# Router logits computed as four column groups and turned by VectorE, with the hand-over from attention to experts reordered

### Which function is being tuned?

```python
def attention(query, key, value, Wq, Wk, Wv, Wo, bo):
    q, k, v = heads(query @ Wq.T), heads(key @ Wk.T), heads(value @ Wv.T)
    w = softmax(einsum('bqhd,bkhd->bhqk', q, k) / 8 + causal + mask)
    return einsum('bhqk,bkhd->bqhd', w, v).reshape(batch, seq, -1) @ Wo.T + bo

def moe(x):
    shared = silu(x @ ws_gate) * (x @ ws_up) @ ws_down
    scores = sigmoid(x @ gate_w.T)                  # logits: 16 per token
    topk_w, topk_idx = top_k(scores, 2)
    topk_w = 2.5 * topk_w / (topk_w.sum(-1) + 1e-20)
    route = zeros((T, 16)).at[arange(T)[:, None], topk_idx].set(topk_w)
    g, u = einsum('th,ehm->etm', x, w_gate), einsum('th,ehm->etm', x, w_up)
    eo = einsum('etm,emh->eth', silu(g) * u, w_down)
    return einsum('te,eth->th', route, eo) + shared

x = x + attention(layernorm(x), ctx, ctx, ...)
x = x + moe(layernorm(x))
```

### Which lines change?

1. Logits: before, a matmul had 128 tokens as its stationary side and the 16 gate columns as its moving side. After, the gate weights, padded to 32 columns, are the stationary side, 128 tokens stream, and the four tiles of a quad go to the four column groups of 32. The result (32 rows of each tile by 128 tokens) is turned by one VectorE transpose in 32x32 blocks within the same PSUM bank.
2. Routing: the four TensorE transposes and ScalarE's copy are gone. VectorE turns the routing weights in one 128x128 transpose (32x32 blocks), and SyncE stores them with four DMAs of 16 rows.
3. Last group: quad 0's transposes are gone with that; the second tile's probability product takes other banks and waits for one copy of ScalarE; the transposes of the attention result come behind it; quad 0's gate products of blocks 0 and 1 come ahead of its up products, each with its own waits; GpSimd makes the high part of the up weights (before: ScalarE) and the low part of the first x2 ahead of its normalisations, and the low part of the gate weights one frame earlier; VectorE finishes quad 0's routing behind all of its subtractions.

```diff
@@ -58,7 +59,7 @@
         last_score_bank = [bank[4], bank[6]]
-        last_pv_bank = [[bank[3], bank[0], bank[1], bank[2]], bank[3:7]]
+        last_pv_bank = [[bank[3], bank[0], bank[1], bank[2]], [bank[7], bank[4], bank[5], bank[6]]]
         score_bank = bank[5:7]
...
         first_key_bank = [bank[4], bank[7], bank[0], bank[1]]
@@ -103,7 +104,7 @@
         bo_col = sb("bo_col", [P, 1])
-        gw_t = sb("gw_t", [P, EXPERTS])
+        gw_t = sb("gw_t", [P, HALF])
         wait_cell = sb("wait_cell", [P, 1])
...
         wq_sum = sb("wq_sum", [P, 4])
@@ -164,14 +165,14 @@
         pt_hi, pt_lo = hid_hi[:, 0:3], hid_lo[:, 0:3]
-        route_f = xt[:].rearrange("p a (k t) -> p (a k) t", t=P)
-        route_fill = route_f[:, :, EXPERTS:P]
+        route_flat, route_t = [xt[:].rearrange("p a t -> p (a t)")[:, P * k:P * k + P] for k in range(2)]
+        route_f = route_flat.rearrange("p (k e) -> p k e", e=HALF)
+        route_fill = route_f[:, :, EXPERTS:HALF]
         wd_fill = [wd_hi[MID:P, 8, :].bitcast(F32), wd_lo[MID:P, 8, :].bitcast(F32)]
...
         xn2 = probs[:, 0].rearrange("p h k -> p (h k)")[:, 0:QT].rearrange("p (n d) -> p n d", n=4)
-        route_t = probs[:, 1].rearrange("p h k -> p (h k)")[0:EXPERTS, 0:QT]
         x2_bank, route_bank = bank[6], bank[5]
...
         beside = lambda b, at, width: b[:, at:at + 4 * width].rearrange("p (t e) -> p t e", e=width)
@@ -212,13 +213,13 @@
         attn_done, attn_copied, attn_turned, x2_made = sem("attn_done"), sem("attn_copied"), sem("attn_turned"), sem("x2_made")
-        ffn_hi_made, ffn_lo_made = sem("ffn_hi_made"), sem("ffn_lo_made")
+        ffn_hi_made, wu_hi_made, ffn_lo_made = sem("ffn_hi_made"), sem("wu_hi_made"), sem("ffn_lo_made")
         route_stored, spread_in = sem("route_stored"), [sem(f"spread_{n}_in") for n in range(8)]
...
         x2_f_made, x2_hi_made, x2_lo_made = sem("x2_f_made"), sem("x2_hi_made"), sem("x2_lo_made")
-        logit_done, logit_step, logit_made, silu_of_logit = sem("logit_done"), sem("logit_step"), sem("logit_made"), sem("silu_of_logit")
-        top_step, route_made, route_turned, route_copied = sem("top_step"), sem("route_made"), sem("route_turned"), sem("route_copied")
+        logit_done, logit_turned, logit_step, logit_made, silu_of_logit = sem("logit_done"), sem("logit_turned"), sem("logit_step"), sem("logit_made"), sem("silu_of_logit")
+        top_step, route_made, route_turned = sem("top_step"), sem("route_made"), sem("route_turned")
         fill_made, zero_made, route_filled = sem("fill_made"), sem("zero_made"), sem("route_filled")
...
         gate_done, up_done, silu_made, scaled = sem("gate_done"), sem("up_done"), sem("silu_made"), sem("scaled")
@@ -277,7 +278,7 @@
             sp.dma_start(bo_col[:], bo.rearrange("(d a) -> d a", a=1)).then_inc(small_in, 16)
-            sp.dma_start(gw_t[:], gate_t).then_inc(small_in, 16)
+            sp.dma_start(gw_t[:, 0:EXPERTS], gate_t).then_inc(small_in, 16)
 
...
             sp.dma_start(xall[:, 8:PAIRS, :], x[:, 8:PAIRS, :]).then_inc(x_late_in, 16)
@@ -298,8 +299,14 @@
 
+            def store_route(quad):
+                sp.wait_ge(route_turned, quad + 1)
+                for j in range(4):
+                    sp.dma_start(routes[bass.ds(quad, 1), :, j * P:(j + 1) * P].rearrange("q e t -> (q e) t"),
+                                 route_t[j * HALF:j * HALF + EXPERTS, :]).then_inc(route_stored, 16)
+
             def route_ready(quad):
-                sp.wait_ge(route_stored, 16 * (quad + 1))
+                sp.wait_ge(route_stored, 64 * (quad + 1))
 
...
                 for a in range(2):
@@ -312,6 +319,7 @@
             def quad_body(quad, first):
+                store_route(quad + 1)
                 route_ready(quad + 1)
...
                     if n == 7 and not first:
@@ -319,8 +327,7 @@
 
-            sp.wait_ge(route_copied, 1)
-            sp.dma_start(routes[0:1].rearrange("q e t -> (q e) t"), route_t).then_inc(route_stored, 16)
+            store_route(0)
             sp.wait_ge(ffn_lo_made, 2)
...
             for n in range(8):
@@ -351,13 +358,14 @@
             nc.gpsimd.memset(minus_half[:], -0.5).then_inc(zero_made, 1)
+            nc.gpsimd.memset(gw_t[:, EXPERTS:HALF], 0.0).then_inc(zero_made, 1)
             step(nc.gpsimd.memset(quarter_of[:], 1.0))
...
             pool.wait_ge(consts_made, 2)
-            pool.wait_ge(zero_made, 2)
+            pool.wait_ge(zero_made, 3)
 
...
                 step(nc.gpsimd.memset(tri_low[:], 0.0))
@@ -454,6 +462,8 @@
                 normalise(group, 1)
+                if last:
+                    weight_low(0)
                 pt_low(group, 1, 0)
...
                 if parity == 1:
@@ -463,20 +473,29 @@
                 shift(group, 1)
-                weight_low(0)
+                weight_high(1)
+                x2_low_first()
                 nc.gpsimd.memset(route_fill, 0.0).then_inc(route_filled, 1)
...
                 pt_low(group, 1, 1)
-                x2_low_first()
                 for k in range(1, 4):
...
 
+            def weight_high(k):
+                hi, lo, raw = ffn_parts[k]
+                pool.wait_ge(ffn_in[k], 16)
+                nc.gpsimd.tensor_tensor(hi, raw, zero_col[:].to_broadcast(list(raw.shape)), ALU.add
+                                        ).then_inc(wu_hi_made, 1)
+
             def weight_low(k):
                 hi, lo, raw = ffn_parts[k]
-                pool.wait_ge(ffn_hi_made, k + 1)
+                if k == 1:
+                    pool.wait_ge(wu_hi_made, 1)
+                else:
+                    pool.wait_ge(ffn_hi_made, max(k, 1))
                 nc.gpsimd.tensor_tensor(lo, raw, hi, ALU.subtract).then_inc(ffn_lo_made, 1)
...
             def x2_low_first():
@@ -628,16 +647,9 @@
                 for k in range(4):
-                    last = nc.tensor.matmul(into[:, k * EXPERTS:(k + 1) * EXPERTS], x2_f[:, k * P:(k + 1) * P],
-                                            gw_t[:], start=True, stop=True)
+                    last = nc.tensor.matmul(into[k * HALF:(k + 1) * HALF, 0:P], gw_t[:],
+                                            x2_f[:, k * P:(k + 1) * P], start=True, stop=True)
                 last.then_inc(logit_done, 1)
-
-            def turn_route(quad, into):
-                pe.wait_ge(route_made, quad + 1)
-                for k in range(4):
-                    last = nc.tensor.transpose(into[:, k * P:(k + 1) * P], route_f[:, k, :], ident[:])
-                last.then_inc(route_turned, 1)
-
 
...
                 pe.wait_ge(wk_in[half], 16)
@@ -748,16 +760,16 @@
                                      start=True, stop=True)
+                pe.wait_ge(zero_made, 3)
                 logits(0, bank[5])
...
                 probs_by_ctx(group, 1, 0, last_pv_bank[0])
-                turn_attn(group - 1, acc[:, GT:2 * GT])
-                pe.wait_ge(r_lo_made, 8 * group + 1)
+                pe.wait_ge(attn_copied, group)
                 pe.wait_ge(scores_copied, 2)
...
                 probs_by_ctx(group, 1, 1, last_pv_bank[1])
-                pe.wait_ge(r_lo_made, 8 * group + 3)
-                turn_route(0, bank[1])
+                pe.wait_ge(r_lo_made, 8 * group + 1)
+                turn_attn(group - 1, bank[3])
 
...
             frame(0, 1)
@@ -768,21 +780,21 @@
 
-            def gate_up(quad, odd, n, ahead=True):
+            def gate_up(quad, odd, n, parts=(True, True)):
 
...
                 if n == BLOCKS - 1:
-                    if ahead:
-                        pe.wait_ge(route_copied, quad + 2)
                     three(route_bank[:], wg_hi[:, n, :], wg_lo[:, n, :], hi, lo).then_inc(gate_done, 1)
...
                     pe.wait_ge(x2_lo_made, quad + 1)
-                at_least(pe, silu_made, bank_free if n != 1 else BLOCKS * quad - 1)
-                three(gate_bank[q][:], wg_hi[:, n, :], wg_lo[:, n, :], hi, lo).then_inc(gate_done, 1)
-                at_least(pe, prod_made, bank_free if n != 1 else BLOCKS * quad - 1)
-                three(up_bank[q][:], wu_hi[:, n, :], wu_lo[:, n, :], hi, lo).then_inc(up_done, 1)
+                if parts[0]:
+                    at_least(pe, silu_made, bank_free if n != 1 else BLOCKS * quad - 1)
+                    three(gate_bank[q][:], wg_hi[:, n, :], wg_lo[:, n, :], hi, lo).then_inc(gate_done, 1)
+                if parts[1]:
+                    at_least(pe, prod_made, bank_free if n != 1 else BLOCKS * quad - 1)
+                    three(up_bank[q][:], wu_hi[:, n, :], wu_lo[:, n, :], hi, lo).then_inc(up_done, 1)
 
...
                 if n == 0:
@@ -807,11 +819,19 @@
                     if first and n == 0:
+                        pe.wait_ge(ffn_lo_made, 1)
+                        pe.wait_ge(r_lo_made, 8 * GROUPS - 6)
+                        gate_up(quad, odd, 0, (True, False))
+                        pe.wait_ge(r_lo_made, 8 * GROUPS - 5)
+                        gate_up(quad, odd, 1, (True, False))
+                        pe.wait_ge(ffn_lo_made, 2)
```

(43 more changed lines are left out.)

### Where does the old version spend its time?

One profiled execution on the slowest core, in us unless ns is written; L12 is line 12 of the kernel. 1 busy time (PEld: TensorE's weight loads), 2 busy tenths in 40 slices (PEclk: granted clock), 3 DMA queues, 4 the chain that ended last, 5 costly groups with the idle time before them and its releaser, 6 DMA issues.

```text
span 480.9 us, 11111 instructions
## 1 busy us (share of the span) xinstructions
PE 461.5 (96%) x3401; PEld 366.1 (76%) x3401; DVE 381.3 (79%) x917; ACT 323.7 (67%) x600; POOL 368.8 (77%) x377
## 2 busy tenths in 40 slices
PE   7989999999999999999999998799999999999995
PEld 4757688787788788778779757587878888888783
DVE  5598888888888988988988979668877777777753
ACT  3676866865866866776776888556766766666552
POOL 5369778878878878777877779578787877877792
PEclk9999999999999999999999999999999999999996
DMA  8041001001001101101100300233242524426241
GB/s 285 1 175 48 16 19 35 23 11 33 23 10 33 33 0 33 33 0 33 33 0 11 135 7 2 85 94 94 87 136 67 185 74 138 126 77 194 68 135 44
DMA packets 20750, 31.64 MB, mean 66 GB/s; under 512 B 3636, under 2 KB 9844, under 8 KB 20596
## 3 DMA queue, kind: packets, MB, share of 16 engines
q1 hardware_dynamic: 19856, 29.77, 19.5%
q10 hardware_dynamic: 868, 1.54, 0.9%
HBM read 28.95 MB, written 2.36 MB: 65 GB/s over the span
## 4 chain that ended last, share of the span: by engine, by line
PE 67%; POOL 13%; DVE 10%; issue 5%; ACT 3%; DMA 1%; POOLq 0%; ACTq 0%; DVEq 0%
PE bank L537 18%; PE bank L539 16%; PE bank L538 16%; PE bank L586 8%; PE bank L602 7%; POOL keys L500 7%; POOL hid_lo L505 2%; DVE keys L1393 1%; DVE hid_lo L1091 1%; DVE r_lo L1091 1%; POOL probs L410 1%; DMA keys<-in_wq 1%; ACT keys L1042 1%; PE bank L631 1%; POOL probs L418 1%
## 5 line engine op out<-in xcount | busy, mean ns | idle before, releaser
L500 POOL TENSOR_TENSOR keys<-keys 128x512 f32<-128x512 f32 x64 | 89.5, 1405 | 27.2 <-DVE keys L1393 25.4
L1091 DVE TENSOR_TENSOR r_lo<-bank,r_hi 128x512 fp32r<-128x512 f32 x128 | 84.3, 675 | 22.0 <-ACT r_hi L850 21.3
L432 POOL TENSOR_TENSOR hid_lo<-pt_raw,hid_hi 128x512 fp32r<-128x512 f32 x48 | 61.5, 1296 | 32.3 <-ACT hid_hi L850 32.3
L850 ACT ACTIVATE keys<-bank 128x512 f32<-128x512 f32 x128 | 75.1, 602 | 11.5 <-PE bank L539 4.3
L850 ACT ACTIVATE r_hi<-bank 128x512 fp32r<-128x512 f32 x128 | 69.0, 598 | 20.0 <-PE bank L602 20.0
L537 PE MATMUL bank<-ct_hi,m_hi 128*128 128x256 f32 x256 | 78.6, 307 | 2.1 <-issue 1.0
L537 PEld LDWEIGHTS bank<-ct_hi,m_hi 128*128 128x128 f32 x256 | 48.5, 190 | 34.1 <-issue 32.6
L537 PE MATMUL bank<-r_hi,b_hi 128*128 128x256 f32 x256 | 72.6, 284 | 0.6 <-DVE r_lo L1091 0.6
L538 PE MATMUL bank<-r_hi,b_lo 128*128 128x256 f32 x256 | 72.4, 283 | 0.0
L539 PE MATMUL bank<-r_lo,b_hi 128*128 128x256 f32 x256 | 72.4, 283 | 0.0
L538 PE MATMUL bank<-ct_hi,m_lo 128*128 128x256 f32 x256 | 72.3, 282 | 0.0
(11 more groups left out here) (157 smaller groups left out, 1123.9 us busy)
## 6 DMA issues: line engine op xcount, KB each, us to landing
keys<-routes SPq DMA_DIRECT2D x128, 128.0 KB, 2.9
ctr<-in_ctx_t SPq DMA_DIRECT2D x16, 128.0 KB, 2.2
xt<-in_x_t SPq DMA_DIRECT2D x16, 128.0 KB, 2.1
craw<-in_ctx SPq DMA_DIRECT2D x16, 128.0 KB, 2.1
out_x<-out_sb SPq DMA_DIRECT2D x8, 256.0 KB, 2.9
xall<-in_x SPq DMA_DIRECT2D x1, 1536.0 KB, 6.4
keys<-in_w_gate SPq DMA_DIRECT2D x1, 576.0 KB, 3.6
keys<-in_wq SPq DMA_DIRECT2D x2, 256.0 KB, 4.1
```

The source lines that it names most:

```text
L432: nc.gpsimd.tensor_tensor(turned_part(pt_lo, r, half), turned_part(pt_raw, r, half), turned_part(pt_hi, r, half), ALU.subtract).then_inc(p ...
L500: nc.gpsimd.tensor_tensor(at, at, ring[:, n, :], ALU.mult).then_inc(scaled, 1)
L850: copy = lambda dst, src: nc.scalar.activation(dst, src, ACT.Copy)
L1091: sub = lambda dst, a, b: nc.vector.tensor_tensor(dst, a, b, ALU.subtract)
```

### How fast was the old version?

| | |
|---|---|
| time, median of 3 | 482.95 us |
| profiled execution, its time / its span | 482.6 us / 480.9 us |
| TensorE (PE) busy, share of the span | 461.5 us, 96% |
| VectorE (DVE) | 381.3 us, 79% |
| GpSimd (POOL) | 368.8 us, 77% |
| ScalarE (ACT) | 323.7 us, 67% |
| TensorE busy from 293 to 308 us (last group, start of the experts) | 10.55 of 15.00 us |
| TensorE busy from 308 to 326 us | 17.96 of 18.00 us |
| TensorE busy from 460 us to the end | 14.91 of 20.90 us |
| mean granted TensorE clock | 0.992 |

### What did the forecast say?

The prediction took TensorE to bound the expert part. From 482.95 us it subtracted 5.8 us for TensorE work removed in seven quads and 2.2 us at the hand-over from attention, giving 475.0 us, range 472.0 to 479.0 us.

### Faster or slower?

Change in run time: -0.46%.

The changed kernel takes 480.77 us (median of 13 runs, 478.66 to 481.77) against 482.36 us before (13 runs beside them, 481.60 to 484.49): a ratio of 0.9954, 95% interval 0.9939 to 0.9969. It is faster by 1.6 us, where 8 us were forecast.

What follows compares the result with a forecast made beforehand.

Steps and rivals of the forecast that it cites:

- TensorE sets the time in the expert part, and what is taken off it moves the end as long as the other engines keep up: Expert part, 350 to 460 us: TensorE, busy 109.57 of 110.00 us, sets the time; work removed per quad moves the end.
- The transposes go (0.43 us) and the logits fall from 0.81 to 0.4 us: TensorE in seven quads preparing a next one: both blocks shrink, saving 0.8 to 0.85 us each, about 5.8 us.
- VectorE's two transposes per quad fit into its idle quarter: VectorE in quads preparing a next one: two added 128x128 transposes fit into its idle time.
- The hand-over from attention to the experts gains 2.2 us that last: Attention's end: the 2.4 us routing wait goes, normalisations about 1 us later give part of another gain back; 2.2 us lasts.
- The strongest way to the other side: Expert quads: VectorE's transposes and GpSimd's fuller last group cancel TensorE's saving, hand-over 1.5 us worse; about 484.5 us; slower 0.03.

### Why was the prediction wrong?

The prediction had the direction right and the size wrong: 475.0 us, 472 to 479, against 480.77 measured.

**TensorE sets the time in the expert part, and what is taken off it moves the end as long as the other engines keep up: this is the step that failed.** It was read from TensorE being busy for 109.57 of 110.00 us between 350 and 460 us, and VectorE and GpSimd for 81.39 and 89.16 us. TensorE did run its 20.02 us per quad without a gap; that the others had room to follow it faster was the error. A dense engine need not be the only bound. GpSimd's scalings, ScalarE's high parts and silus and VectorE's low parts and products release each other round a loop that takes 20.1 us per quad (from a quad's first scaling to the next one's: 20.09 us in one quad and 20.04 on the mean of four before, 20.12 us after), and TensorE had 20.02 us of work in a quad. The two bounds stood less than 0.1 us apart. The change took 0.88 us per quad off TensorE alone and left the loop as it was: the main cause of the missing gain is this loop. With 0.87 us of idle transposes put back on TensorE in each quad the kernel took 480.20 us, the same as without; with the loop cut, by making two of VectorE's subtractions per quad on 64 of 512 columns, it took 474.42 us, its quads 19.3 to 19.6 us. The same cut brought the kernel before from 482.44 to 478.29 us, but left its quads at TensorE's 20.02 us: there the loop set only the end.

**The transposes go (0.43 us) and the logits fall from 0.81 to 0.4 us.** Right: 0.43 us gone, 0.36 us for the logits. The seven quads times 0.83 us, 5.8 us, were a sum of TensorE's work and not of time; of them nothing arrived, as the time did not move when 0.87 us per quad were put back.

**VectorE's two transposes per quad fit into its idle quarter.** Right by the traces, for a sharper reason: they fall into time that VectorE spends waiting for GpSimd inside its next subtraction. Without them GpSimd's sequence kept 20.10 us per quad and ended 0.3 us earlier; the kernel took 479.03 us, a difference of 1.7 us that its clock at the end and the other set of runs blur. That GpSimd and VectorE are idle for 19 and 26% of that time did not mean slack: the idle time is where one waits for the other in the loop.

**The hand-over from attention to the experts gains 2.2 us that last.** TensorE's 2.4 us wait for the first quad's routing went as forecast, and GpSimd's normalisations came 1.2 us later (293.16 instead of 291.96 us). TensorE's transposes of the experts' input (x2), ahead of the last attention sum, came 3.0 us earlier (305.03 instead of 308.04). How much of that lasts is read from the traces alone, since the new order was not run without the other two parts of the change. The lasting part is read on GpSimd: its scaling of block 4 in quad 0 comes 1.7 us earlier (321.36 instead of 323.10), quad 5's first scaling 1.2 us (414.31 instead of 415.51), its last low part 1.4 us (469.68 instead of 471.06), and the span ends 1.4 us earlier. This is nearly the whole measured gain of 1.6 us; the term was oversized by 0.8 us. In quad 0 GpSimd sat idle 1.7 and 1.3 us before its scalings, which wait for the broadcast of the routing weights; the new order sends it later (issued from 308.5 us on instead of 306.3):

```profile
312.09 1.29 POOL L519 TENSOR_TENSOR keys<-keys 128x512 f32<-128x512 f32 x1 [1.69 <-issue]
314.67 1.29 POOL L519 TENSOR_TENSOR keys<-keys 128x512 f32<-128x512 f32 x1 [1.29 <-DMA keys<-routes]
```

These are lines of GpSimd's timeline of the changed kernel; for the first of the two waits the profile names no releaser. With VectorE finishing that routing ahead of the last subtractions of the attention the first wait was gone and the first scaling came at 310.78 us, but those transposes of TensorE came 1.55 us later and 0.3 us was left at the end (479.28 us), so which of the two eats the rest of the 3.0 us stays open.

**The strongest way to the other side, products and scalings delayed by the fuller VectorE, did not happen.** GpSimd's sequence is 0.03 us longer in the quad compared and 0.08 us on the mean of four quads. What happened was closer to it than to the forecast in kind: TensorE waits in every quad for what it saved, not because the others became slower but because they never were faster.

### What carries over to other kernels?

When one engine is dense, read the period of the others too: if another engine's first operation of an iteration recurs at nearly the same distance, with idle gaps that are the same every time (here 1.23 us), there is a loop of dependences as long as the dense engine's work, and taking work off the dense engine may buy nothing, as here. Idle time within such a loop is not slack. Before a large saving is summed over the iterations, leave the work out of the kernel before, even with a false result, and time that (no run here did). Adding idle work instead answers only half: where the time does not move, as in the changed kernel, taking work away won't move it either; but with two bounds side by side, as in the kernel before, added work would lengthen the quads (an estimate, from its 20.02 us of work against a loop of 20.1; it was not run) and still say nothing of what its removal brings.

### What did the runs show of the hardware?

**VectorE's operations with two SBUF inputs and GpSimd's exclude each other.** In the kernel before, VectorE's 128x512 low part takes 675 ns with the minuend in PSUM and 1155 ns on average with both operands in SBUF, up to 1651 ns. Where GpSimd is idle the latter takes 0.68 us too (at 412.95 us in the changed kernel, between GpSimd's operations that end at 412.63 and start at 414.31). Beside GpSimd it ends about 0.55 us after the GpSimd operation that was running. GpSimd's scaling takes 1.30 us and 1.75 us when it starts beside such an operation. The Trainium skill, page "SBUF — State Buffer", section "SBUF: two separate sides", says that the two share a port pair which one of them holds for a whole instruction while the other is blocked, and counts a VectorE operation with two SBUF inputs among those, against a GpSimd operation that reads SBUF; the traces agree with that.

**TensorE's granted clock at the end is worth about 1.6 us.** Behind TensorE's last wait for GpSimd its last nine products (0.23 us apart at full clock) run 0.43 us apart in some executions. Windows of the kernel before and of the kernel with sixteen added transposes, in that order (stretch, length, busy us of TensorE's matmuls, its weight loads, VectorE, ScalarE and GpSimd, then the granted clock, DMA share and GB/s):

```profile
473.00:480.00 7.00, 3.99 (x12) 2.44 (x10) 1.17 (x2) 0.60 (x1) 0.00 (x0) 0.52 0.10 37
```

```profile
473.00:480.00 7.00, 3.06 (x14) 2.03 (x13) 2.58 (x4) 1.42 (x3) 0.77 (x1) 1.00 0.15 56
```

0.52 of full speed is the lower of the two levels, 1.2 of 2.4 GHz, for nearly all of the stretch. The clock fell after a wait of 2.08 us in the kernel before and stayed up after one of 0.76 us in the one with sixteen added transposes; with a wait of 2.3 us it fell in the changed kernel's profiled execution and not in that of the kernel which finishes quad 0's routing first. From the start of GpSimd's last low part to the end of the span it is 9.8 us with the low clock (480.9 - 471.06 before, 479.5 - 469.68 after) and 8.2 us without (480.7 - 472.49 with the sixteen transposes, 477.6 - 469.37 with the routing first). The changed kernel's 13 runs spread over 3 us, those at a mean clock of 0.998 or more between 478.66 and 480.00 us; a difference of 1 to 2 us between medians of four runs has to be checked against this.
